# First batch's gate exponential moved behind the last gelu, and one query transfer issued by SyncE alone

## The chip, the cores and the metric

The kernel runs on one core of a Trainium2 chip. A core has five engines that each run their own list of instructions: TensorE (PE in the profile, with PEld for its weight loads), VectorE (DVE), ScalarE (ACT), GpSimd (POOL) and SyncE (SP), which here issues most transfers. The engines meet through semaphores that the kernel sets and waits for itself. Each engine runs its list in the order in which it is written, so an instruction that waits holds up everything behind it on that engine. The metric is the device time of one execution in microseconds (us), median of 3 runs.

## The reference

Input x has shape (16, 256, 256): 16 batches of 256 positions with 256 features. Two layers, each `x + s * silu(g)` on a layer-normed input:

- Layer 0: `s` is a diagonal complex recurrence (32 states) over the positions, and `g = proj2(gelu(proj1(xn)))` with 1024 hidden units.
- Layer 1: `s` is a latent attention of 16 heads (query 128 + 64 rotated parts, keys and values from a latent of 64, causal softmax, output product). `g` is a dense product plus a gated low-rank part: router logits to 8 experts, softmax, the best two renormalised to a gate, `mid = (x @ lora_A) * gate`, then `mid @ lora_B`.

```
xn = _layernorm(x);  s = L0_attn(xn);  g = silu(L0_ffn(xn));  x = x + s * g
xn = _layernorm(x);  s = L1_attn(xn);  g = silu(L1_ffn(xn));  x = x + s * g
```

## The kernel before

Layer 0 runs in 8 chunks of two batches. A loop over `g` from 0 to 69 (`L0_STEPS`) is written out once for each engine, 8 steps to a chunk: in step `g` PE computes one block of 128 hidden units (`l0_up`), ACT applies the gelu and a rounded copy (`l0_gelu`), DVE makes the rest of the split (`h_low`), and PE uses the block two steps later (`l0_down`). So block 63, the last gelu of all, is up in step 63 and down in step 65. Products are split in three parts (high and low halves), hence three matmuls for each.

The last steps of this loop already hold the start of layer 1 for batch 0. The ones that matter:

- `l1_gate(0)` on DVE is a generator that is advanced 4 stages in each step from 58. Its first half ends with the logits less their maximum, `ex` (semaphore `gsub`); then it idles for `GATE_REST` stages; its second half needs the exponential (`gx`) and ends with the gated parts in `ML` (`gated`): a difference, a sum, a reciprocal, a scaled gate, two products (lines 1489 to 1502).
- `gate_exp(0)` on ACT, line 997, is that exponential, in step 61, so between gelu 60 and gelu 61. ACT holds one set of function tables at a time: gelu and exp are in different sets, and the compiler places an `ACT_TABLE_LOAD` where the set changes. Tanh runs under either set without a load.
- `l1_tm(0)` on PE, line 661, turns the gated parts (two transposes), in step 64, ahead of `l0_down(62)`. Then come `l0_down(63)` and the first queries of layer 1.
- `l0_y(7, 1)` on PE, line 586, is the last recurrence output. It needs its bank freed by `states_out(7, 0)` on DVE, line 1375. `states_out(7, 1)` follows on DVE, then `h_low(63)`.

Layer 1 runs in steps `n`, ten units of attention scores to a batch (`ORDER`), all batches in one pipeline. The rotated queries of half h of batch b go this way: PE product (`l1_q`, odd u), DVE product with cosines and sines (`turn_queries`, line 1541), POOL sum (`queries_sum`, lines 1965 and 1966), then eight transfers of 64 KB that bring them to the layout of the score products (`place(b, h)`, line 416). For the latents, sixteen transfers (`spread(b)`, line 487) copy them four times over. SP issues these in the fixed order place(0,0), place(0,1), place(1,0), spread(0), place(1,1), spread(1), place(2,0), spread(2), place(2,1), and then, per batch, place, spread, place. Of place(0,0) and place(1,0), ACT issues half: heads 2 and 3. For place(1,0) that is in step n = 5, ahead of the exponentials `exps(4)`.

Two rules of the code tie later work to the transfers. First, `turn_queries` of DVE writes the buffer that an earlier transfer reads, so `turn_queries(1, 2)` waits until place(1,0) has landed, `turn_queries(2, 0)` for place(1,1), and `turn_queries(2, 2)` for place(2,0). Second, six PSUM banks go round in a ring (`shared_bank_order`), and a product may start when the user of the sixth place before it is done: the low-rank product of batch 2, `l1_lora(2)` on PE, takes the bank of the query block that `turn_queries(2, 2)` reads.

Of the kernel before, what the change touches and what calls it, by code (L numbers as in the profile page):

```python
# [54 lines left out]
Q0_AT = {}  # L55
KV_AT, GATE_AT, SCALE_AT, NORM_AT, YN_AT = 1, 2, 6, 0, 4
TURN_AT, TM_AT, TK_AT, LORA_AT, MISC_AT = 6, 6, 8, 8, (8, 9)
GATE_REST = 9
L0_STEPS = 70
RING = 6  # L60

# [116 lines left out]
def build(nc, x, consts, rows, vecs, w1t, w2t, b1c, bt, ct, nuth, wqn, wkbt, wqr, wkva, wvbt, wo,  # L178
          baset, lorab, loraa, routert, out):
    ctx = ExitStack()  # L180
    with ctx:
        SEM = {name: ctx.enter_context(nc.semaphore(name)) for name in SEMAPHORES}

        def sb(name, shape, dt=F32, where=ctx):
# [103 lines left out]
                                                                         w=2, j=2, n=8, g=2)  # L288
# [134 lines left out]
        def _(e):  # L423
            w = Waits(e, SEM)
# [67 lines left out]
            for n in range(STEPS + 2):  # L492
                b, m = n // UNITS, n % UNITS
                for u in Q0_AT.get(n - 2, ()):
                    if u % 4 == 3:
                        place(e, w, 0, u // 4)
                c, i = divmod(n - 2, UNITS)
                if 0 <= c < NB - 1:
                    for u in queries_at(c + 1, i):
                        if u % 4 == 3:  # L500
                            place(e, w, c + 1, u // 4, range(2 if c == 0 and u == 3 else 4))
                if n == 5:
                    spread(0)
                if n == 9:
                    spread(1)
                if m == SCALE_AT and 0 < b < NB - 1:
                    spread(b + 1)
                for qt in range(2):
                    if (d := due("C", n - 1, qt)) is not None:
                        k = 2 * d + qt  # L510
                        w.wait_ge("oc", k + 1)
                        e.dma_start(out[:, k * D:(k + 1) * D], fo[qt][:, :]).then_inc(SEM[f"out{qt}"], 16)
# [4 lines left out]
        def _(e):  # L517
            w = Waits(e, SEM)
# [254 lines left out]
            for g in range(L0_STEPS):  # L773
                if g == 56:
                    w.wait_ge("woh", 4)
                    w.wait_ge("wol", 4)
                    l1_turn(0, wbank)
                if g == 57:
                    l1_misc(0, 0, wbank)
                if g == 59:  # L780
                    w.wait_ge("mi", 1)
                    l1_misc(0, 1, wbank)
                if g == 64:
                    w.wait_ge("mi", 2)
                    l1_tm(0, wbank)
                if g == 66:
                    w.wait_ge("mt", 1)
                    w.wait_ge("mtl", 1)
                    l1_tk(0, wbank)
                if g < 8 * NC:  # L790
                    l0_up(g // 8, g % 8)
                if g in (5, 12, 20, 28, 36, 44, 52, 60):
                    c = (5, 12, 20, 28, 36, 44, 52, 60).index(g)
                    l0_bu(c)
                if g in (10, 14, 22, 30, 38, 46, 54, 62):
                    c = (10, 14, 22, 30, 38, 46, 54, 62).index(g)
                    l0_y(c, 0)
                if g == 21:
                    w_nope(0, 0)
                if g == 25:  # L800
                    w_nope(0, 1)
                if g == 28:
                    w_nope(1, 0)
                if g == 30:
                    w_nope(1, 1)
                if g == 38:
                    w_o(0, 0)
                if g == 46:
                    w_o(0, 1)
                if g == 51:  # L810
                    w_o(1, 0)
                if g == 53:
                    w_o(1, 1)
                c, r = divmod(g - 6, 8)
                if r == 0 and 0 <= c < NC - 1:
                    l0_turn(c + 1, 1)
                c, r = divmod(g - 4, 8)
                if r == 0 and 0 <= c < NC - 1:
                    l0_turn(c + 1, 0)
                if 0 <= g - 2 < 8 * NC:  # L820
                    l0_down((g - 2) // 8, (g - 2) % 8)
                if g == 65:
                    l1_q(0, 1)
                if g == 66:
                    l1_q(0, 3)
                if g in (11, 16, 23, 31, 39, 47, 55, 63):
                    c = (11, 16, 23, 31, 39, 47, 55, 63).index(g)
                    l0_y(c, 1)
# [14 lines left out]
            for n in range(STEPS):  # L843
                b, m = n // UNITS, n % UNITS
# [35 lines left out]
        def _(e):  # L880
            w = Waits(e, SEM)
# [185 lines left out]
            for g in range(L0_STEPS):  # L1067
                c, r = divmod(g - 10, 8)
                if r == 0 and 0 <= c < NC:
                    l0_tanh(c, 0)  # L1070
                c, r = divmod(g - 10, 8)
# [3 lines left out]
                    misc(0, 0, wbank)  # L1075
                if g == 59:
                    misc(0, 1, wbank)
                if g == 61:
                    gate_exp(0)
                if g == 3:  # L1080
                    b_high()
# [47 lines left out]
                c, r = divmod(g - 4, 8)  # L1129
                if r == 0 and 0 <= c < NC - 1:  # L1130
                    x_high(c + 1, 0)
                c, r = divmod(g - 6, 8)
# [14 lines left out]

            for n in range(STEPS):
                b, m = n // UNITS, n % UNITS
                if n == 5:  # L1150
                    place(e, w, 1, 0, (2, 3))
                c, i = b, m
                if 0 <= c < NB - 1 and i == TM_AT:
                    mids(c + 1, jof("tm", c + 1))
                c, i = b, m
                if 0 <= c < NB - 2 and i == TURN_AT:
                    y_high(c + 2, jof("ty", c + 2))
                c, i = divmod(n - 1, UNITS)
                if 0 <= c < NB - 1 and i == TK_AT:
                    keys(c + 1, jof("tk", c + 1))  # L1160
                for u in Q0_AT.get(n - 1, ()):
                    if u % 2 == 0:
                        queries(0, u)
                c, i = divmod(n - 1, UNITS)
                if 0 <= c < NB - 1:
                    for u in queries_at(c + 1, i):
                        if u % 2 == 0:
                            queries(c + 1, u)
                c, i = divmod(n - 1, UNITS)
                if 0 <= c < NB - 1 and i == LORA_AT:  # L1170
                    gate_tanh(c + 1)
                if m == YN_AT and b + 2 < NB:
                    normed(b + 2)
                for qt in range(2):
                    if (d := due("L", n, qt)) is not None:
                        latents(d, qt)
                if m == SCALE_AT and b + 1 < NB:
                    weighed(b + 1)
                c, i = divmod(n - 1, UNITS)
                if 0 <= c < NB - 2 and i in MISC_AT:  # L1180
                    t = MISC_AT.index(i)
                    misc(c + 2, t, jof("mi", 2 * (c + 2) + t))
                if 0 <= n - 1 < TOTAL:
                    exps(n - 1)
                c, i = divmod(n - 1, UNITS)
                if 0 <= c < NB - 1 and i == GATE_AT:
                    gate_exp(c + 1)

        @block.vector
        def _(e):  # L1190
            w = Waits(e, SEM)
# [268 lines left out]
            def l1_gate(b):  # L1460
# [21 lines left out]
                for t in range(2):  # L1482
                    j = e.tensor_scalar(ex[:, t, :, :], LR[:, t, 0:4:2, :], top[:, t, 0:1], None, ALU.subtract)
                j.then_inc(SEM["gsub"], 1)
                for _ in range(GATE_REST):
                    yield
                G = ex[:, :, 0, :]
                w.wait_ge("gx", b + 1)
# [684 lines left out]
```

## Time and profile before

| what | value |
|---|---|
| median of 3 runs | 803.28 us (803.16 to 805.17) |
| profiled execution, own time | 803.25 us |
| its span in the profile | 801.4 us |
| PE busy | 781.8 us, 98% |
| DVE busy | 699.8 us, 87% |
| ACT busy | 523.6 us, 65% |
| POOL busy | 466.3 us, 58% |

The profiled execution lies 1.85 us above its span (time around the program) and 0.03 us below the median, so a microsecond of the span is a microsecond of the time. Layer 0 takes the stretch up to about 245 us of the span. The change touches 229 to 244 us (end of layer 0) and 273 us on (SP's queue).

### The profile page before, as it was taken

How to read it: one execution, taken by the hardware profiler on the slowest of the kernel's cores; microseconds unless marked ns; L12 is line 12 of the kernel's file. 1: busy time of each engine (PE TensorE's matmuls, PEld its weight loads, DVE VectorE, ACT ScalarE, POOL GpSimd, SP SyncE). 2: the span in 40 equal slices, each digit the busy share in tenths (PEclk: the TensorE clock that was granted, in tenths of full speed). 3: DMA queues.
4: the chain of work that ended last, by engine and by line, in shares of the span. 5: the costliest groups of instructions: out<-in, count | busy, mean ns of one | idle time of the engine just before them, and what ended most of it. 6: DMA issues, size and time to landing. Idle time of an engine off the chain costs nothing.

```text
span 801.4 us, 23023 instructions
## 1 busy us (share of the span) xinstructions
PE 781.8 (98%) x7912; PEld 716.3 (89%) x7912; DVE 699.8 (87%) x2647; ACT 523.6 (65%) x1612; POOL 466.3 (58%) x1245
## 2 busy tenths in 40 slices
PE   7999999999999999999999999999999999999978
PEld 5988999888889889899998999899999998999957
DVE  6898787887788899999898999999999899998885
ACT  4554455455563787777767777677777777777672
POOL 6833022022334686775868668686776867769653
PEclk9999999999999999999999999999999999999999
DMA  8610011000001322232222322223222222322210
GB/s 304 243 32 4 1 67 67 1 1 1 2 10 35 55 45 44 53 58 46 51 39 47 57 52 51 38 45 58 51 54 37 46 48 54 59 38 47 44 40 29
DMA packets 101333, 41.15 MB, mean 51 GB/s; under 512 B 91744, under 2 KB 98400, under 8 KB 100576
## 3 DMA queue, kind: packets, MB, share of 16 engines
q1 hardware_dynamic: 98896, 38.89, 21.8%
q8 instruction: 63, 1.03, 0.6%
q10 hardware_dynamic: 2320, 0.79, 0.4%
q14 instruction: 54, 0.44, 0.2%
HBM read 14.47 MB, written 4.19 MB: 23 GB/s over the span
## 4 chain that ended last, share of the span: by engine, by line
PE 82%; DVE 6%; POOL 5%; SPq 3%; issue 2%; ACT 1%; DMA 1%; ACTq 0%; POOLq 0%; DVEq 0%
PE bank L522 57%; PE bank L728 10%; PE bank L750 8%; PE bank L721 2%; POOL SM L1972 2%; PE bank L586 1%; SPq L416 1%; SPq L487 1%; POOL par L1811 1%; PE bank L596 1%; DVE PT L1593 1%; PE bank L636 1%; DVE SM L1570 1%; PE bank L539 1%; POOL QA L1965 1%
## 5 line engine op out<-in xcount | busy, mean ns | idle before, releaser
L1019 ACT ACTIVATE SM<-SM,stb 128x32 f32<-128x32 f32 (+7 forms) x512 | 206.1, 404 | 65.9 <-DVE stb L1570 61.4
L1972 POOL TENSOR_SCALAR SM<-SM,stb 128x32 f32<-128x32 f32 (+7 forms) x512 | 195.0, 400 | 78.8 <-DVE stb L1577 77.3
L522 PE MATMUL bank<-yh,wq_lo 128*128 128x256 f32 x512 | 150.5, 294 | 0.0
L522 PE MATMUL bank<-yh,wq_hi 128*128 128x256 f32 x512 | 144.7, 283 | 0.0
L522 PE MATMUL bank<-yl,wq_hi 128*128 128x256 f32 x512 | 144.5, 282 | 0.0
L728 PE MATMUL bank<-KT,QT 128*128 128x192 f32 (+4 forms) x640 | 121.1, 328 | 3.1 <-DVE stb L1570 3.1
L1570 DVE CUSTOM_DVE_ANT_0 SM<-bank,CONST 128x224 f32<-128x224 f32 (+3 forms) x320 | 97.0, 346 | 22.1 <-PE bank L728 19.5
L728 PEld LDWEIGHTS bank<-KT,QT 128*128 128x128 f32 x640 | 97.5, 190 | 6.8 <-DVE stb L1570 5.1
L1593 DVE STREAM_TRANSPOSE PT<-SM 128x128 f32<-128x128 f32 (+2 forms) x232 | 99.5, 460 | 3.0 <-PE bank L750 2.7
L522 PEld LDWEIGHTS bank<-yh,wq_lo 128*128 128x128 f32 x512 | 97.1, 190 | 1.4
L522 PEld LDWEIGHTS bank<-yh,wq_hi 128*128 128x128 f32 x512 | 97.0, 190 | 0.0
L522 PEld LDWEIGHTS bank<-yl,wq_hi 128*128 128x128 f32 x512 | 97.0, 189 | 0.0
L1019 ACT ACTIVATION_READ_ACCUMULATOR SM<-SM,stb 128x1 f32 x512 | 96.1, 188 | 0.0
L904 ACT ACTIVATE hs<-bank,B 128x512 f32<-128x512 f32 x64 | 43.9, 686 | 74.0 <-PE bank L522 68.5
L1965 POOL TENSOR_TENSOR QA<-QA 128x256 f32<-128x256 f32 x62 | 46.6, 752 | 64.0 <-DVE QA L1541 64.0
L1541 DVE TENSOR_TENSOR QA<-bank,TR 128x512 f32<-128x512 f32 x124 | 79.3, 681 | 0.5 <-DMA QT<-QA 0.3
L991 ACT ACTIVATE QT<-bank 64x512 f32<-64x512 f32 x128 | 75.3, 588 | 6.5 <-PE bank L522 5.0
L522 PE MATMUL bank<-woe_hi,ol 128*128 128x256 f32 x256 | 75.4, 295 | 0.6 <-DVE ol L1615 0.6
L522 PE MATMUL bank<-w2h,hl 128*128 128x256 f32 x256 | 74.3, 290 | 0.0
L522 PE MATMUL bank<-w2l,hh 128*128 128x256 f32 x256 | 72.4, 283 | 0.0
L522 PE MATMUL bank<-w2h,hh 128*128 128x256 f32 x256 | 72.3, 283 | 0.0
L522 PE MATMUL bank<-woe_hi,oh 128*128 128x256 f32 x256 | 72.1, 282 | 0.0
(218 smaller groups left out, 2080.7 us busy)
## 6 DMA issues: line engine op xcount, KB each, us to landing
QT<-QA SPq DMA_DIRECT2D x240, 64.0 KB, 2.1
PT<-KV SPq DMA_DIRECT2D x256, 16.0 KB, 1.8
out<-fo SPq DMA_DIRECT2D x32, 128.0 KB, 2.0
X<-in_x SPq DMA_DIRECT2D x7, 512.0 KB, 10.7
stage<-in_wqn SPq DMA_DIRECT2D x2, 1024.0 KB, 9.8
stage<-in_wo SPq DMA_DIRECT2D x2, 1024.0 KB, 5.0
stage<-in_w1t SPq DMA_DIRECT2D x4, 256.0 KB, 5.4
stage<-in_w2t SPq DMA_DIRECT2D x2, 512.0 KB, 6.3
```

What stands on the lines that cost most here:

```text
L522: i = e.matmul(dst, a, b, start=(first and j == 0), stop=(last and j == 2), skip_group_check=skip)
L721: j = e.matmul(sbank[n % 2][32 * i:32 * i + 32, at:to], KT[b % 3][:, p, 32 * kb:32 * kb + 32], Q[:, :, kb:3, i, :], start=True, stop=True)
L728: j = e.matmul(sbank[n % 2][:, at], Q[:, q, :, :].rearrange("p h c -> p (h c)"), KT[b % 3][:, p, 0:32 * q + 32], start=True, stop=True)
L750: j = e.matmul(sums[64 * half:64 * half + 64, :, 32 * q:32 * end], C[rows_, kb // 2, at], PT[rows_, 2 * half:2 * half + 2, kb, q:end, :], ...
L904: e.activation(hs[g % 2][:, :], fbank[g % 2][:, :], ACT.Gelu, bias=B1[:, g % 8:g % 8 + 1]).then_inc(SEM["gelu"], 1)
L991: i = e.activation(QT[r, (2 * b + g // 2) % 3, p, :, g % 2:4:2, :].rearrange("p n j c -> p j n c"), src[r, :, :, :], ACT.Copy)
L1019: i = e.activation(M[:, at], M[:, at], ACT.Exp, bias=S[:, 0, j:j + 1], scale=-1.0, accum_out=S[:, 1, j:j + 1])
L1541: i = e.tensor_tensor(A[:, part, :, :, g % 2, :], src, TR[:, part, :].rearrange("p (n c) -> p n c", n=8).unsqueeze(1).broadcast_to([128, 2 ...
L1570: i = e.tensor_tensor_reduce(M[:, at], bk[:, at], mask[:, 224 - 32 * q:256], 1.0, 3e38, ALU.add, ALU.min, S[:, 0, j:j + 1])
L1593: return e.transpose(PT[:, slot, 0:k, q:q + some, :].rearrange("p k q c -> p q k c"), src)
L1965: e.tensor_tensor(A[:, 0, 0, :, :], A[:, 0, 0, :, :], A[:, 1, 1, :, :], ALU.subtract)
L1972: i = e.tensor_scalar(P[:, at], P[:, at], S[:, 2, j:j + 1], 1.0, ALU.mult, ALU.mult)
```

## The change

Four edits. `gate_exp(0)` moves on ACT from step 61 to step 64, behind gelu 63. The second half of `l1_gate(0)` on DVE starts after 22 idle stages instead of 9, for the first batch alone, which is step 64 instead of step 60. `l1_tm(0)` on PE moves from step 64 to step 65, so behind `l0_down(62)` and ahead of `l0_down(63)`. All eight transfers of place(1,0) are issued by SP; ACT issues none of them.

```diff
-GATE_REST = 9
+GATE_REST, FIRST_REST = 9, 22
@@ sync
-                            place(e, w, c + 1, u // 4, range(2 if c == 0 and u == 3 else 4))
+                            place(e, w, c + 1, u // 4)
@@ tensor
-                if g == 64:
+                if g == 65:
                     w.wait_ge("mi", 2)
                     l1_tm(0, wbank)
@@ scalar
-                if g == 61:
+                if g == 64:
                     gate_exp(0)
...
-                if n == 5:
-                    place(e, w, 1, 0, (2, 3))
@@ vector, l1_gate
-                for _ in range(GATE_REST):
+                for _ in range(GATE_REST if b else FIRST_REST):
                     yield
```

On DVE, from the end of the last recurrence on: `hl` is `h_low`, `xn<-bank` is `states_out`, `lg`, `lv` and `ML` are the gate. Before:

```order
L1489 TENSOR_TENSOR lg<-lg 128x2x8
L1491 TENSOR_REDUCE lv<-lg 128x2
L1336 TENSOR_TENSOR hl0<-hs0,hh0 128x512
L1368 TENSOR_TENSOR xn1<-xn1,VEC0 128x512
L1494 RECIPROCAL lv<-lv 128x2
L1496 SCALAR_TENSOR_TENSOR lg<-lg,lv 128x2x8
L1502 TENSOR_TENSOR ML<-ML,lg 128x128 x2
L1336 TENSOR_TENSOR hl1<-hs1,hh1 128x512
```

The same place of DVE after the change, from `states_out(7, 0)` on (lines after the edit are two lower):

```order
L1373 TENSOR_TENSOR xn1<-bank,xn1 128x512
L1334 TENSOR_TENSOR hl2<-hs0,hh2 128x512
L1366 TENSOR_TENSOR xn1<-xn1,VEC0 128x512
L1373 TENSOR_TENSOR xn1<-bank,xn1 128x512
L1334 TENSOR_TENSOR hl0<-hs1,hh0 128x512
L1487 TENSOR_TENSOR lg<-lg 128x2x8
L1489 TENSOR_REDUCE lv<-lg 128x2
L1492 RECIPROCAL lv<-lv 128x2
L1494 SCALAR_TENSOR_TENSOR lg<-lg,lv 128x2x8
L1500 TENSOR_TENSOR ML<-ML,lg 128x128 x2
```

The six gate instructions stood ahead of the first `states_out` of the last chunk; they now stand behind the second one and behind `h_low(63)`, in one piece.

On SP, the issues of the first batches (`QT` is what place fills, `PT<-KV` is spread). Before:

```order
L416 DMA QT<-QA 32x8x64 x4
L416 DMA QT<-PT 32x8x64 x8
L416 DMA QT<-QA 32x8x64 x4
L487 DMA PT<-KV0 32x2x64 x16
L416 DMA QT<-QA 32x8x64 x8
L487 DMA PT<-KV1 32x2x64 x16
L416 DMA QT<-QA 32x8x64 x8
```

After:

```order
L416 DMA QT<-QA 32x8x64 x4
L416 DMA QT<-PT 32x8x64 x8
L416 DMA QT<-QA 32x8x64 x8
L487 DMA PT<-KV0 32x2x64 x16
L416 DMA QT<-QA 32x8x64 x8
L487 DMA PT<-KV1 32x2x64 x16
L416 DMA QT<-QA 32x8x64 x8
```

The third row, place(1,0), has eight issues instead of four. Both spreads and the next two places stand behind it.

## Rows read from the trace of the kernel before

**Rows 1.** Page, part 1: busy us, share of the span and instructions of each engine

```profile
PE 781.8 (98%) x7912; PEld 716.3 (89%) x7912; DVE 699.8 (87%) x2647; ACT 523.6 (65%) x1612; POOL 466.3 (58%) x1245
```

**Rows 2.** Busy time by stretch, most of layer 1: us, then engines in the row's order

```profile
300.00:750.00 450.00, 450.00 (x5368) 420.62 (x5353) 417.69 (x1841) 332.71 (x1178) 321.99 (x843) 1.00 0.27 49
```

**Rows 3.** Timeline, PE, end of layer 0: start, us, what, [idle before <-releaser]

```profile
240.77 1.10 PE L586 MATMUL bank<-RR,Z 128*128 128x256 f32 x4 [0.85 <-DVE xn L1375]
241.71 0.38 PE L661 MATMUL bank<-CONST,ML 128*128 128x128 f32 x2
241.85 0.36 PE L522 MATMUL bank<-w2h,hl 128*128 128x256 f32 x1
...
243.37 0.36 PE L522 MATMUL bank<-w2h,hl 128*128 128x256 f32 x1
```

**Rows 4.** Timeline, DVE, end of layer 0

```profile
234.12 0.17 DVE L1489 TENSOR_TENSOR lg<-lg 128x16 f32<-128x16 f32 x1
...
234.53 0.69 DVE L1336 TENSOR_TENSOR hl<-hs,hh 128x512 fp32r<-128x512 f32 x1
...
235.74 0.16 DVE L1494 RECIPROCAL lv<-lv 128x2 f32<-128x2 f32 x1
...
236.15 0.49 DVE L1502 TENSOR_TENSOR ML<-ML,lg 128x128 f32<-128x128 f32 x2
236.56 0.68 DVE L1336 TENSOR_TENSOR hl<-hs,hh 128x512 fp32r<-128x512 f32 x1
...
239.93 0.69 DVE L1375 TENSOR_TENSOR xn<-bank,xn 128x512 f32<-128x512 f32 x1
...
241.93 0.69 DVE L1375 TENSOR_TENSOR xn<-bank,xn 128x512 f32<-128x512 f32 x1
242.53 0.69 DVE L1336 TENSOR_TENSOR hl<-hs,hh 128x512 fp32r<-128x512 f32 x1
```

**Rows 5.** Timeline, ACT: table loads, gate exponential, copy of gelu 63

```profile
229.22 1.28 ACT L997 ACT_TABLE_LOAD   x1
230.51 0.23 ACT L997 ACTIVATE lg<-lg 128x32 f32<-128x32 f32 x1
...
239.25 0.63 ACT L908 ACTIVATE hh<-hs 128x512 fp32r<-128x512 f32 x1
...
262.59 1.28 ACT L1019 ACT_TABLE_LOAD   x1
```

**Rows 6.** Timeline, SP: issues from place(1,0) to place(2,0); us is the issuing time

```profile
273.22 2.67 SPq L416 DMA_DIRECT2D QT<-QA  x4
275.94 10.22 SPq L487 DMA_DIRECT2D PT<-KV  x16
286.79 5.76 SPq L416 DMA_DIRECT2D QT<-QA  x8
292.79 11.10 SPq L487 DMA_DIRECT2D PT<-KV  x16
303.99 6.30 SPq L416 DMA_DIRECT2D QT<-QA  x8
```

**Rows 7.** Waits of SP from 326 to 340 us: us in total, times, longest

```profile
SPq L416 <- POOL QA L1966: 8.4, 1, 8.4
```

**Rows 8.** Timeline, DVE: a reciprocal, and turn_queries(1,2), (2,0) and (2,2)

```profile
277.56 0.18 DVE L1577 RECIPROCAL stb<-stb 128x3 f32<-128x3 f32 x1 [0.30 <-ACT SM L1019]
...
280.84 1.27 DVE L1541 TENSOR_TENSOR QA<-bank,TR 128x512 f32<-128x512 f32 x2
...
296.15 1.28 DVE L1541 TENSOR_TENSOR QA<-bank,TR 128x512 f32<-128x512 f32 x2
...
311.91 1.29 DVE L1541 TENSOR_TENSOR QA<-bank,TR 128x512 f32<-128x512 f32 x2 [0.32 <-DMA QT<-QA]
```

**Rows 9.** Timeline, ACT: the exponentials behind ACT's part of place(1,0)

```profile
276.18 0.40 ACT L1019 ACTIVATE SM<-SM,stb 128x128 f32<-128x128 f32 x1 [3.97 <-issue]
```

**Rows 10.** Timeline, PE: first matmuls of l1_lora(1) and l1_lora(2)

```profile
278.81 0.35 PE L522 MATMUL bank<-wm_hi,yl 128*128 128x256 f32 x1 [0.40 <-issue]
...
314.18 0.28 PE L522 MATMUL bank<-wm_hi,yl 128*128 128x256 f32 x1
```

## The prediction

> **What bounds the kernel now.** I read the page's busy times first, then the stretches, then PE's waits, and last the timelines of the engines that PE waits for. PE is busy 781.8 of 801.4 us [rows 1], and from 300 to 750 us it has no idle time at all [rows 2]. So a microsecond that PE loses or gains before 300 us reaches the end, unless a later event sets PE's time anyway. What an engine beside PE gains counts only where PE waits for it. In the stretches that the change touches there are three such places: PE's wait of 0.85 us for `states_out(7, 0)` on DVE ahead of `l0_y(7, 1)` [rows 3], a pause of 0.40 us ahead of `l1_lora(1)` [rows 10], and, on DVE, the wait of 0.32 us for the transfer of place(2,0) [rows 8]. The last is the one to keep in mind: it says that SP's queue is already late for DVE there.
>
> **Gate and exponential, at the end of layer 0.** The gate's second half leaves two slots of DVE: from 234.12 to 234.53 and from 235.74 to 236.56, 0.41 + 0.82 = 1.23 us [rows 4]. `states_out(7, 0)`, at 239.93, stands behind both and comes up to 1.23 us earlier. PE waited 0.85 us for it, so that wait goes and `l0_y(7, 1)` starts at 240.77 - 0.85 = 239.92 [rows 3]. From its start to the next PE instruction are 0.94 us (240.77 to 241.71), and `l0_down(62)` takes 1.52 us (241.85 to 243.37) [rows 3]. In the new order it follows directly: PE would be through with it at 239.92 + 0.94 + 1.52 = 242.38, and asks for the gated parts.
>
> Are they there? `states_out(7, 1)` starts 1.16 us after `l0_y(7, 1)` (241.93 less 240.77), so at 241.08. `h_low(63)` follows 0.60 us later (242.53 less 241.93), the gate another 0.60 us later, at 242.28 [rows 3, 4]. Its slots are 1.23 us, and its last product runs 0.08 us beyond its slot (236.15 + 0.49 less 236.56) [rows 4]: the gated parts are done at 243.59. PE started 0.15 us after the DVE instruction it waited for (240.77 against 239.93 + 0.69), so the transposes start at 243.74. They take 0.14 us, and `l0_down(63)` begins at 243.88 instead of 243.37 [rows 3]. So a new wait of 1.36 us (243.74 less 242.38) takes the place of the 0.85 us, and PE comes out 0.5 us later. Behind the waiting transposes stand `l0_down(63)`, the queries and all of layer 1; nothing before 262 us lets PE make it up, since it runs without a wait.
>
> The exponential itself is in time: the copy of gelu 63 ends at 239.25 + 0.63 = 239.88, then 1.28 us of table load and 0.23 us of exponential [rows 5], about 241.45 with the gaps, ahead of the 242.28 at which DVE asks for it. What it pushes back on ACT, the scaling of batch 0's latents, is needed by PE only after `l0_down(63)` and a query block. The Trainium skill (ScalarE: Activation LUTs, What ACT_TABLE_LOAD costs) counts 1283 ns of load and about 1380 ns of drain, 2.66 us for a change of set. The load agrees with the row; of a drain the trace shows nothing, since the exponential starts 0.01 us after the load's end. By the page's figure the exponential would end at about 242.8, and the sum would be 0.5 us higher.
>
> Bounds for this part: -0.85 us, if the gated parts were ready when PE asks, and +0.8 us, if the gate's chain with its waits is a quarter longer than 1.23 us. I take +0.5 us, what the rows give directly.
>
> Two table loads go with it: the one back to gelu and the one at 262.59 [rows 5]. The first lay where ACT would have waited for PE's next block. After the second, exponentials start 1.28 us earlier, but PE has no wait from 262 us until the scores of step 5, and DVE waits for PE there. I count nothing for either; without that cover each would be worth up to 1.28 us.
>
> **ACT without the four transfers.** ACT stood still for 3.97 us before `exps(4)` [rows 9]. Without it, the exponentials follow DVE's maxima directly, DVE's wait of 0.30 us for them [rows 8] goes, and the 0.40 us of PE ahead of `l1_lora(1)` shrink with it [rows 10], since the low halves of the gated parts stand behind that reciprocal on DVE. That is worth 0.3 us to PE (bounds 0 and 0.4).
>
> **SP with eight.** Four issues took 2.67 us, so eight take 5.34, and place(1,0) ends at 278.56 instead of 275.89 [rows 6]. Other eights took 5.76 and 6.30 us; I go by the pace of this place and keep 6.30 us as the upper end. Does place(1,0) itself come late? DVE was released at 311.91, that is 1.62 us after SP had finished place(2,0) (303.99 + 6.30) [rows 6, 8]. By this, place(1,0) has landed at 280.18, and `turn_queries(1, 2)` asks at 280.84 or 0.3 us earlier [rows 8]: no wait, or 0.6 us with 6.30 us of issuing.
>
> Behind it SP has spread(0), place(1,1), spread(1) and place(2,0), and only one gap: spread(0) ended at 286.16 and place(1,1) began at 286.79, 0.63 us [rows 6]. So 2.67 - 0.63 = 2.04 us of delay go on to place(1,1) and, with no gap behind that (292.79 + 11.10 = 303.89 against 303.99), to place(2,0). Place(1,1) would land at 286.79 + 5.76 + 1.62 + 2.04 = 296.2 us, when `turn_queries(2, 0)` asks at 296.15: about even, and the 0.3 us gained above may be spent there [rows 6, 8]. Place(2,0) is the one that bites: DVE waited for it already. Now `turn_queries(2, 2)` starts at 313.95 instead of 311.91 and frees its bank at 315.24 instead of 313.20. `l1_lora(2)` on PE, which takes that bank, stood at 314.18, with 0.98 us to spare [rows 8, 10]. With the 0.1 us or so from DVE to PE it starts at 315.3: PE loses 1.1 us. Whatever DVE or PE gain between 273 and 311 us is lost in this wait, since its end is set by SP; so the 0.3 us count nothing here. The same transfers do not bite again: SP waits 8.4 us for POOL between 326 and 340 us [rows 7], where the delay ends.
>
> Bounds for the SP part: -0.3 us (no new wait, ACT's gain kept) and +2.1 us (eight issues in 6.30: a delay of 3.0 us).
>
> **Sum.** +0.5 and +1.1 us make +1.6 us on the profiled execution's 803.25 us, so 804.8 us. That execution is 0.03 us below the median, so the figure stands for the median too. A difference under 0.3% (2.4 us) can't be told from no change here; the forecast lies inside.
>
> **Rivals.**
> 1. SP keeps up: the issuing in one queue is quicker than 0.67 us each, or place(2,0) finds its time. For it: with the 0.98 us to spare at `l1_lora(2)`, half of the delay is harmless [rows 10]. Against: DVE's wait at 311.91 shows no reserve on SP's side. Then +0.5 - 0.3 = +0.2 us, 803.5 us. The Trainium skill (DMA: Bandwidth & Descriptors, Issuing engines are not separate DMA queues) speaks for this: starting transfers from several engines saves only the sequencer's time, usually small beside the transfer. By that rule nothing is lost in giving all eight to SP, 803.5 us; the trace disagrees, with 2.67 us for issuing four and 1.62 us from the last issue's end to DVE's release.
> 2. The gate comes off the path: PE doesn't wait for the gated parts, as its time between the two is longer than I take it or DVE's chain shorter. For it: 0.85 us of real wait vanish. Against: the chain is all in single durations from rows, and 1.36 us have to go. With SP harmless too: -0.85 - 0.3 = -1.15 us, 802.1 us.
> 3. Slower: SP falls behind by 3 us. If the eight issues take 6.30 us, as for place(2,0), the delay is 6.30 - 2.67 - 0.63 = 3.0 us, `turn_queries(2, 2)` starts at 314.9, and `l1_lora(2)` at 316.3: 2.1 us lost at that one place. With the gate's part at its upper end, 0.8 us, +2.9 us, 806.1 us. It decides from a delay of about 2.9 us on. Against: four took 2.67 us at this very place.
>
> **How the numbers follow.** Chances: forecast 0.56 (own range 804.0 to 805.8), rival 1 0.20, rival 2 0.11, rival 3 0.13. Slower by over 0.3%: nearly all of that in rival 3 (0.10) and the forecast's upper tail (0.02), 0.12. Faster by over 0.3%: only if rival 2 is twice its size, 0.03. Within 0.3%: 0.85. The range goes from 802.4, which leaves out rival 2's lower half, to 806.0, which leaves out about half of rival 3.
>
> **What would show it.** In the profile after: no wait of PE ahead of the last recurrence product, and one of 1.2 to 1.5 us ahead of the two transposes of the gated parts; one table load for the exponential, none at the first softmax; eight issues of place(1,0) in 5.3 to 5.8 us, spread(0) directly behind; `turn_queries(2, 2)` waiting about 2.3 us for the transfer, and PE about 1.1 us ahead of `l1_lora(2)`. I am wrong if the transposes find their data ready, if SP has a gap ahead of place(2,0), or if PE waits in a later batch for a place that the delay reached.

## The result, and the profile after

| kernel | median, us | runs | ratio to before, 95% interval |
|---|---|---|---|
| before (beside the changed kernel) | 803.26 | 22 | |
| changed | 804.96 (803.61 to 807.55) | 22 | 1.0018 [1.0010, 1.0026] |
| changed, measured again later (before 802.94, 35 runs) | 804.53 (803.96 to 807.92) | 12 | 1.0023 [1.0011, 1.0035] |

The change costs 1.6 to 1.7 us of the median, and both intervals leave out 1.000. The first profile of the changed kernel is of its quickest execution, 803.61 us with a span of 801.8 us; the second has a span of 804.6 us. Both are read here.

The first two readings are the page's busy times (part 1) and the long stretch of layer 1. In the first profile PE is still the bound, without idle time from 300 to 750 us [rows 1, 2]; ACT has two table loads less.

```profile
PE 782.8 (98%) x7912; PEld 716.2 (89%) x7912; DVE 699.4 (87%) x2647; ACT 521.0 (65%) x1610; POOL 466.9 (58%) x1245
```

```profile
300.00:750.00 450.00, 450.00 (x5367) 420.60 (x5352) 417.02 (x1840) 332.43 (x1177) 320.64 (x842) 1.00 0.27 49
```

**A zero for comparing.** Profiles differ by up to 2.5 us in when they reach the end of layer 0. So positions are compared below as counted from the start of `l0_y(7, 0)` of the same profile, the last recurrence product ahead of the edited lines of PE. The edits take work of ACT and DVE away from just ahead of this point [rows 4, 5], but PE does not feel it: from the recurrence product before it to `l0_y(7, 0)` are 22.91 to 22.93 us in all twelve profiles. In the kernel before it starts at 234.65, and `l1_lora(3)`, the last mark used, at 348.10:

```profile
234.65 1.03 PE L586 MATMUL bank<-RR,Z 128*128 128x256 f32 x4
...
348.10 0.28 PE L522 MATMUL bank<-wm_hi,yl 128*128 128x256 f32 x1
```

PE of the changed kernel, first profile (line numbers past 1149 are 2 lower than before): `l0_y(7, 0)`, `l0_y(7, 1)`, the turn of the gated parts, `l0_down(63)`, `l1_lora(1)`, the first value product, `l1_lora(2)`, `l1_lora(3)`.

```profile
234.15 1.03 PE L586 MATMUL bank<-RR,Z 128*128 128x256 f32 x4
...
239.26 1.02 PE L586 MATMUL bank<-RR,Z 128*128 128x256 f32 x4
...
242.99 0.41 PE L661 MATMUL bank<-CONST,ML 128*128 128x128 f32 x2 [1.28 <-DVE ML L1500]
243.15 0.36 PE L522 MATMUL bank<-w2h,hl 128*128 128x256 f32 x1
...
278.14 0.35 PE L522 MATMUL bank<-wm_hi,yl 128*128 128x256 f32 x1
...
298.43 3.81 PE L750 MATMUL bank<-PT 32*64 32x512 f32 x96 [1.09 <-DVE PT L1591]
...
314.19 0.36 PE L522 MATMUL bank<-wm_hi,yl 128*128 128x256 f32 x1
...
348.20 0.28 PE L522 MATMUL bank<-wm_hi,yl 128*128 128x256 f32 x1
```

The wait of 0.85 us for `states_out` is gone [rows 3]; 1.28 us for the gated parts stand in its place. The 0.40 us ahead of `l1_lora(1)` are gone too [rows 10]. At `l1_lora(3)` PE is (348.20 - 234.15) - (348.10 - 234.65) = 0.60 us behind.

DVE and ACT show where the 1.28 us come from: the second recurrence output (240.33), the low half of gelu 63 (240.93, not shown), then the gate's second half from 241.53 to 242.35 + 0.49 = 242.84 [rows 4]. ACT's exponential ended at 240.93, 0.6 us ahead of the gate [rows 5].

```profile
238.18 0.69 DVE L1373 TENSOR_TENSOR xn<-bank,xn 128x512 f32<-128x512 f32 x1
...
240.33 0.69 DVE L1373 TENSOR_TENSOR xn<-bank,xn 128x512 f32<-128x512 f32 x1 [0.26 <-PE bank L586]
...
241.53 0.17 DVE L1487 TENSOR_TENSOR lg<-lg 128x16 f32<-128x16 f32 x1
...
242.35 0.49 DVE L1500 TENSOR_TENSOR ML<-ML,lg 128x128 f32<-128x128 f32 x2
```

```profile
238.75 0.63 ACT L908 ACTIVATE hh<-hs 128x512 fp32r<-128x512 f32 x1
239.40 1.28 ACT L997 ACT_TABLE_LOAD   x1
240.70 0.23 ACT L997 ACTIVATE lg<-lg 128x32 f32<-128x32 f32 x1
```

SP's queue, first profile (start, issuing time, count), answers to [rows 6]:

```profile
272.94 5.17 SPq L416 DMA_DIRECT2D QT<-QA  x8
278.15 11.10 SPq L487 DMA_DIRECT2D PT<-KV  x16
289.35 5.16 SPq L416 DMA_DIRECT2D QT<-QA  x8
294.74 11.14 SPq L487 DMA_DIRECT2D PT<-KV  x16
305.98 5.16 SPq L416 DMA_DIRECT2D QT<-QA  x8
```

Whether SP is late is seen beside POOL, whose sums (line 1964, before line 1966) make the data that a place sends. Before, the last sums for place(1,1) and place(2,0):

```profile
286.03 0.74 POOL L1966 TENSOR_TENSOR QA<-QA 128x256 f32<-128x256 f32 x1
...
302.87 0.73 POOL L1966 TENSOR_TENSOR QA<-QA 128x256 f32<-128x256 f32 x1
```

and in the changed kernel:

```profile
285.36 0.72 POOL L1964 TENSOR_TENSOR QA<-QA 128x256 f32<-128x256 f32 x1
...
302.02 0.77 POOL L1964 TENSOR_TENSOR QA<-QA 128x256 f32<-128x256 f32 x1
```

Before, SP began place(1,1) 0.02 us after its sums (286.79 less 286.77) and place(2,0) 0.39 us after (303.99 less 303.60). After, it begins 3.27 us (289.35 less 286.08) and 3.19 us (305.98 less 302.79) late. DVE then waits for both [rows 8]:

```profile
296.13 1.29 DVE L1539 TENSOR_TENSOR QA<-bank,TR 128x512 f32<-128x512 f32 x2 [0.58 <-DMA QT<-QA]
...
312.76 1.29 DVE L1539 TENSOR_TENSOR QA<-bank,TR 128x512 f32<-128x512 f32 x2 [1.00 <-DMA QT<-QA]
```

PE's position against the kernel before, in us (+ is later), at the marks that the experiments use; all from first matmuls in PE's timelines:

| kernel | keys of batch 0 (246) | lora(1) (279) | values (298) | lora(2) (314) | lora(3) (348) |
|---|---|---|---|---|---|
| changed | +0.29 | -0.17 | +0.48 | +0.51 | +0.60 |
| changed, again | +0.39 | -0.08 | +0.11 | +1.26 | +1.34 |
| 1 gate alone | +0.29 | +0.21 | +0.22 | +0.22 | +0.22 |
| 2 place alone | -0.01 | -0.48 | +0.37 | +0.93 | +1.00 |
| 3 later turn | -0.88 | -1.27 | -0.44 | +0.31 | +0.39 |
| 4 spreads later | +0.30 | -0.08 | +0.18 | +0.52 | +0.52 |
| 6 later turn, place shared | -0.89 | -0.89 | -0.89 | -0.88 | -0.88 |
| 7 the same, one head on ACT | -0.88 | -1.27 | -1.28 | -1.28 | -1.28 |
| 7 once more | -0.88 | -1.27 | -1.28 | -1.27 | -1.18 |
| 8 one head, behind exps(4) | -0.89 | -1.27 | -1.29 | -0.92 | -0.82 |
| before, again | -0.02 | -0.02 | -0.03 | -0.03 | -0.03 |

The last row says what the measure is worth where no transfer sets PE's time: two profiles of the kernel before agree within 0.03 us at every mark. Those of the changed kernel differ by 0.1 us at the first two marks and by 0.75 us at the last two, so there one profile does not stand for the kernel.

### The profile page after: what moved, and what is told of

Read it like the earlier page. It is cut to its first block, busy times and chain, and to the rows that moved or that the text cites. A ratio compares the mean times of both kernels' runs of the same rounds, so it can differ in the third digit from the quotient of the medians.

```text
span 801.8 us, 23020 instructions
## 1 busy us (share of the span) xinstructions
PE 782.8 (98%) x7912; PEld 716.2 (89%) x7912; DVE 699.4 (87%) x2647; ACT 521.0 (65%) x1610; POOL 466.9 (58%) x1245
## 4 chain that ended last, share of the span: by engine, by line
PE 86%; SPq 4%; DVE 3%; issue 2%; POOL 1%; ACT 1%; DMA 1%; POOLq 0%; DVEq 0%; ACTq 0%
PE bank L522 59%; PE bank L728 11%; PE bank L750 8%; PE bank L721 3%; SPq L487 2%; SPq L416 2%; PE bank L586 1%; POOL par L1809 1%; PE bank L596 1%; PE bank L636 1%; PE bank L539 1%; DMA QT<-QA 1%; PE bank L610 1%; PE bank L661 0%; DVE PT L1591 0%
```

## Experiments

Runs 1 to 4 were timed together (before 802.96 us, 33 runs), then runs 5 to 8 on the same chip (before 802.94 us, 35 runs), then 9 and 10 on another (before 803.23 us, 23 runs). Diffs are against the changed kernel.

**1. The gate's edits alone.**

```diff
-place(e, w, c + 1, u // 4)
+place(e, w, c + 1, u // 4, range(2 if c == 0 and u == 3 else 4))
+                if n == 5:                      # ACT
+                    place(e, w, 1, 0, (2, 3))
```

> The gate's three edits alone; place(1,0) is split between SP and ACT as before. Theory (the two parts cost separately): PE still waits about 1.3 us ahead of the two transposes of the gated parts and no longer the 0.85 us ahead of the last recurrence product, so PE is 0.3 us late at the first queries; one table load fewer at the first softmax gives nothing; SP issues four and four, so there is no new wait of DVE for place(1,1) and place(2,0) at 296 and 312 us, and ACT's stop of 3.97 us stays. Time 803.6 us against 803.3 us before. Rival A (the gate is the whole loss): 805 us, as the changed kernel. Rival B (SP is the whole loss, the gate even gains): 803.0 us or less.

Measured: 803.38 us, ratio 1.0001 [0.9991, 1.0011]; PE +0.29 us at the keys and +0.22 at `l1_lora(3)`. The wait for the gated parts is the same 1.28 us:

```profile
242.91 0.41 PE L661 MATMUL bank<-CONST,ML 128*128 128x128 f32 x2 [1.28 <-DVE ML L1502]
```

The gate costs 0.2 to 0.3 us of PE, on its own not to be told from nothing in the median.

**2. SP's eight issues alone.**

```diff
-GATE_REST, FIRST_REST = 9, 22
+GATE_REST = 9
...
-                if g == 65:   # PE: l1_tm(0)
+                if g == 64:
...
-                if g == 64:   # ACT: gate_exp(0)
+                if g == 61:
...
-                for _ in range(GATE_REST if b else FIRST_REST):
+                for _ in range(GATE_REST):
```

> place(1,0) by SP alone; the gate as before. Theory: ACT's stop before the exponentials of step 4 goes and PE gains 0.4 us at the low-rank product of batch 1; then DVE waits about 0.6 us for place(1,1) and about 1 us (0.3 before) for place(2,0), where the gain is lost and 0.3 to 1 us more. Time 803.6 to 804.5 us. Rival A (the gate is the whole loss): 803.3 us or less, no wait of DVE over 0.4 us for these transfers. Rival B (SP is the whole loss): 805 us.

Measured: 805.05 us, ratio 1.0025 [1.0012, 1.0038]. PE is 0.48 us ahead at `l1_lora(1)`, as ACT no longer stands, then loses 0.85 us at the first values and 0.56 us at `l1_lora(2)`: +1.00. So most of the change's loss is SP's.

**3. The turn of the gated parts behind `l0_down(63)` of the same step, the rest as changed.**

```diff
-                if g == 65:
-                    w.wait_ge("mi", 2)
-                    l1_tm(0, wbank)
...
+                if g == 65:
+                    w.wait_ge("mi", 2)
+                    l1_tm(0, wbank)
```

> The changed kernel, with the two transposes of the gated parts on PE one block later: behind l0_down(63) instead of ahead of it. Theory: the wait of 1.3 us is only a wait for DVE's gate, so with 1.4 us of other work ahead the wait goes and PE is 1.2 to 1.3 us earlier at the first queries than in the changed kernel; as SP's queue sets the time of turn_queries at 296 and 312 us from the same events, shifted with the rest, most of it is kept: 803.7 us against 805.0 us. Rival (what is gained before 245 us is given back at the keys' transposes, which wait for the copies of the gated parts in the same bank): a new wait of about 1 us ahead of them at 246 us, 805 us.

Measured: 803.65 us, ratio 1.0011 [0.9999, 1.0024], as the theory had it; that is 0.69 us above the kernel before, where the changed kernel lies 1.6 to 1.7 us above it. The wait is gone (the turn starts at 243.27 without one), and PE is 0.88 us ahead at the keys, 1.27 at `l1_lora(1)`; the rival's wait at the keys did not come. From there to `l1_lora(2)` PE loses 1.58 us, about as much as in run 2 (1.41 us), and stands at +0.31. PE's profile, the turn and `l1_lora(2)`, then SP's place(1,0) and place(2,0):

```profile
243.27 0.38 PE L661 MATMUL bank<-CONST,ML 128*128 128x128 f32 x2
...
313.99 0.35 PE L522 MATMUL bank<-wm_hi,yl 128*128 128x256 f32 x1
```

```profile
271.85 5.16 SPq L416 DMA_DIRECT2D QT<-QA  x8
...
304.93 6.02 SPq L416 DMA_DIRECT2D QT<-QA  x8
```

SP's late transfers set PE's place here, but they move with what PE gains at the end of layer 0, since SP starts place(1,0) when the queries are ready. Counted from `l0_y(7, 0)`, place(1,0) begins at 37.70 us (38.57 before, 38.88 in the second profile of the changed kernel, run 5). Place(2,0) took about as long as in that profile (6.02 and 6.17 us), and its end and `l1_lora(2)` come 0.94 and 0.95 us earlier than there. So most of the 1.27 us gained at the keys against that profile (-0.88 and +0.39) is kept, with SP's delay on top. Against the first profile of the changed kernel only 0.20 us are left, because place(2,0) took 5.16 us there.

**4. spread(1) behind place(2,0), spread(2) behind place(2,1).**

```diff
-                if n == 9:
+                if n == 15:
                     spread(1)
-                if m == SCALE_AT and 0 < b < NB - 1:
+                if m == (9 if b == 1 else SCALE_AT) and 0 < b < NB - 1:
```

> The changed kernel, with spread(1) on SP behind place(2,0) instead of ahead of it, and spread(2) behind place(2,1). Theory: place(2,0) no longer stands behind 16 other issues, DVE's wait at 312 us goes (1.0 us, and the 0.3 us of before too), place(1,1) and its wait of 0.6 us at 296 us stay as they are: PE's loss after 296 us goes from about 0.1 us or more to none; time 804.0 to 804.6 us against 805.0 us. Rival A (SP's delay is hidden at 312 us anyway): the same 805.0 us. Rival B (the later spreads come late for the weighted sums of batch 1 and 2): PE waits there for the transfers, 805.5 us or more.

Measured: 805.05 us, ratio 1.0025 [1.0015, 1.0034]; PE +0.52 at `l1_lora(3)`. Place(2,0) now begins at 304.51, 0.03 us after its sums, and the trace lists no wait of DVE for a transfer. But place(1,1) still stands behind spread(0): `turn_queries(2, 0)` starts at 297.30, 1.62 us after the last issue of place(1,1), and PE loses 0.26 us at the values. A further 0.34 us goes between the values and `l1_lora(2)`. It lies in the score products at 303.75, which take 1.78 us up to the next product, against 1.45 in the changed kernel (302.57); runs 2 and 3 wait 0.2 us for DVE in the same products. What delays them in run 4 is not shown. The edit takes SP's second delay away and does not bring the time back; the median is no better than the changed kernel's.

**5. The changed kernel again, for a second profile.**

> The changed kernel a second time, for a second profile. The first profile came from the quickest of its 22 runs, and there SP issued the eight transfers of place(2,0) in 5.16 us; where the same eight took 6.0 to 6.3 us, one single issue among them had taken 1.5 to 1.8 us in place of 0.6. Theory (SP is late for its own data): place(1,1) again starts about 3 us after POOL has the queries ready and place(2,0) 2.5 to 3.5 us after (before: 0.02 and 0.39 us); counted from l0_y(7, 0), PE stands 0.6 us behind the kernel before at l1_lora(3) if all issues are quick, 1.2 to 1.6 us if one of place(2,0) is slow; median 804.4 to 805.2 against 803.0. Rival (the first profile was simply lucky somewhere else, and SP's lateness does not bind): the loss at l1_lora(3) is 0.3 us, the gate's alone, whatever the issues take.

Measured: 804.53 us, +1.34 us at `l1_lora(3)`, as expected with a slow issue. DVE's `turn_queries(2, 2)`, then PE's `l1_lora(2)`:

```profile
313.58 1.29 DVE L1539 TENSOR_TENSOR QA<-bank,TR 128x512 f32<-128x512 f32 x2 [1.64 <-DMA QT<-QA]
```

```profile
315.01 0.35 PE L522 MATMUL bank<-wm_hi,yl 128*128 128x256 f32 x1 [0.69 <-DVE QA L1539]
```

This is the predicted wait at the predicted place, 0.69 us of the forecast 1.1. The eight issues ahead of it took 6.17 us, against 5.16 in the first profile:

```profile
305.79 6.17 SPq L416 DMA_DIRECT2D QT<-QA  x8
```

**6. The best of both: the later turn of run 3, place(1,0) shared with ACT as before.**

> Gate edits of the change, but PE's turn of the gated parts another place later, behind l0_down(63); place(1,0) shared by SP and ACT as before. Theory (the gate's loss is the new wait for the parts, and with place shared SP is in time): the wait ahead of the turn goes, PE is 0.9 us ahead of the kernel before at the keys of batch 0, and since place(1,0) starts when POOL is ready, all that SP does moves with it, so that the 0.9 us are still there at l1_lora(3): 802.0 to 802.3 against 803.0. Rival (SP's transfers hold PE between 290 and 315 us whatever comes before): ahead by 0.9 us at 245 us, by 0.3 or less at l1_lora(3): 802.7 to 803.2.

Measured: 802.46 us, ratio 0.9995 [0.9982, 1.0008]. PE is 0.88 us ahead from the keys to `l1_lora(3)`, at every mark: with SP in time, the gain at the end of layer 0 is kept whole. The rival, that the transfers hold PE whatever comes before, is out.

**7. A dose: ACT issues one head of place(1,0), SP three.** The diff is against run 6.

```diff
-range(2 if c == 0 and u == 3 else 4)
+range(3 if c == 0 and u == 3 else 4)
-                    place(e, w, 1, 0, (2, 3))
+                    place(e, w, 1, 0, (3,))
```

> As the run with place(1,0) shared, but ACT issues one head of place(1,0) (two transfers) and SP three (six). A dose between four issues on SP and eight. Theory (a threshold: SP's delay is 1.34 us less the 0.63 us gap, 0.7 us; place(1,1) has some 1.9 us of reserve, and l1_lora(2) 0.98): place(1,1) starts 0.7 us after POOL is ready, DVE waits about 1 us at turn_queries(2, 2), PE waits for neither; PE at l1_lora(3) is 0.9 to 1.1 us ahead of the kernel before, 802.0 to 802.3. Rival (in proportion: each issue that moves to SP costs PE; eight cost 1.2 to 1.3 us beside four, in the run with the later turn): half of that, ahead by only 0.3 us, 802.6 to 802.9.

Measured: 802.58 us, ratio 1.0003 [0.9991, 1.0014]; PE 1.28 us ahead. SP and PE:

```profile
272.16 3.87 SPq L416 DMA_DIRECT2D QT<-QA  x6
...
286.79 5.59 SPq L416 DMA_DIRECT2D QT<-QA  x8
...
303.61 5.83 SPq L416 DMA_DIRECT2D QT<-QA  x8
```

```profile
277.36 0.36 PE L522 MATMUL bank<-wm_hi,yl 128*128 128x256 f32 x1
...
312.72 0.28 PE L522 MATMUL bank<-wm_hi,yl 128*128 128x256 f32 x1
```

Six issues cost PE nothing and bring all of ACT's gain (no pause ahead of `l1_lora(1)`), where eight cost 1.4 to 1.6 us from `l1_lora(1)` to `l1_lora(2)` in runs 2 and 3. So there is a threshold, not a price for each issue. It lies close to six: in run 10, the same kernel, SP's end already sets PE's place (last table of this section).

**8. The same head issued by ACT behind `exps(4)`.**

> As the last, but ACT issues its head behind exps(4) instead of ahead of it. Theory (ACT's issues cost only because exps(4) waited behind them): PE's pause of 0.40 us ahead of l1_lora(1) shrinks to 0.1 or nothing; place(1,0) lands at about the same time as when SP is through with its six; PE at l1_lora(3) 0.2 to 0.4 us ahead of the run with the head ahead of exps(4), if no later wait takes it: 801.8 to 802.2. Rival (the issues delay the later exponentials and the copies of banks instead): the 0.4 us turn up ahead of l1_lora(1) or a later product all the same, and the time is that of the run with the head ahead or 0.3 us more.

Measured: 802.14 us, ratio 0.9993 [0.9981, 1.0005]. Nothing more is gained at `l1_lora(1)`, as run 7 had already all of it, and 0.37 us is lost at `l1_lora(2)`, where PE waits for DVE and DVE 1.52 us for place(2,0). SP began place(1,0) at the same point as in run 7, but its five groups of issues up to the end of place(2,0) took 0.59 us more in sum (-0.15 to +0.29 us each). The theory's gain did not come. The loss is of the size that the rival gave for a later product, but PE loses it through place(2,0) and not through ACT's exponentials or copies, and the median is no higher than run 7's. Whether SP's slower pace is chance (run 10 took 0.26 us more in sum than run 7, with the same code) or comes of ACT's later issues, one profile can't tell.

**9. The kernel before against itself.**

> The kernel before, unchanged, against itself, for a second profile and for the size of a difference that means nothing. What is asked of it is the end of the run. In the first profile of the kernel before, PE waits 2.65 us for a transfer at 766.58 us of the span and goes on at full granted clock; in all nine profiles of the other kernels the granted clock falls to 0.5 for 3.4, 6.8 or 10.2 us just behind that same wait, and the stretch from l1_lora(3) to the end is 0.3, 2.3 or 3.5 us longer. Theory (the fall at the end is chance and no doing of the edits): here too it can show, with 0.3 us or more; the ratio is 1.000 within 0.0015. Rival (the edits bring it on): the stretch is again free of it, 449.5 to 449.6 us from l1_lora(3) to the end.

Measured: 803.08 us, ratio 0.9999 [0.9983, 1.0014]. The profile is again free of the fall of the clock at the end, which is the rival's answer; more on it in the last section.

**10. Run 7 once more.**

> The kernel with one head of place(1,0) on ACT and the later turn once more. Theory: PE at l1_lora(3) 1.0 to 1.3 us ahead of the kernel before, counted from l0_y(7, 0), and the median 0.4 to 1.2 us below it. Rival (the first profile was one of the lucky ones; SP's slow issue can hit this kernel too, as it did the changed one): ahead by only 0.2 to 0.6 us, with DVE waiting 1.5 us or more at turn_queries(2, 2).

Measured: 802.54 us, ratio 0.9984 [0.9967, 1.0000]; PE 1.27 us ahead at `l1_lora(2)`, 1.18 at `l1_lora(3)`. No interval shows runs 6 to 8 faster than the kernel before, but all four medians lie 0.4 to 0.8 us below it, and some 2 us below the changed kernel.

**What ties the SP runs together.** From the end of SP's last issue of place(2,0) to the start of `l1_lora(2)`, in us:

| kernel | end of issues | lora(2) | between |
|---|---|---|---|
| changed | 311.14 | 314.19 | 3.05 |
| changed, again | 311.96 | 315.01 | 3.05 |
| 2 place alone | 313.17 | 316.22 | 3.05 |
| 3 later turn | 310.95 | 313.99 | 3.04 |
| 8 one head, behind exps(4) | 309.61 | 312.65 | 3.04 |
| 10 one head, again | 308.51 | 311.56 | 3.05 |
| 7 one head | 309.44 | 312.72 | 3.28 |
| before | 310.29 | 314.18 | 3.89 |
| 1 gate alone | 309.79 | 313.82 | 4.03 |
| 6 later turn, place shared | 308.85 | 312.91 | 4.06 |
| 4 spreads later | 310.58 | 315.67 | 5.09 |

In six profiles the distance is 3.04 or 3.05 us, whatever came before: there SP sets PE's time one for one. Before, there were 3.89 - 3.05 = 0.84 us to spare. PE's place at `l1_lora(2)` is the later of two times, its own and SP's end plus 3.05. In the same six profiles, and in no other, PE falls back by another 0.07 to 0.10 us up to `l1_lora(3)`.

Place(1,1) follows the same rule. Before, its issues ended 3.60 us ahead of `turn_queries(2, 0)` (292.55 and 296.15); DVE starts 1.62 us after the last issue where it waits (296.13 less 294.51), so 1.98 us were to spare. Take how much later its issues end than before, counted from `l0_y(7, 0)`, less 1.98 and less PE's offset at `l1_lora(1)`: this gives 0.65 and 0.20 us for the two profiles of the changed kernel and 0.85, 0.84 and 0.26 for runs 2 to 4. PE lost 0.65, 0.19, 0.85, 0.83 and 0.26 us from `l1_lora(1)` to the values.

## Why the prediction was right

804.8 us were forecast with 804.0 to 805.8 as its own range; the medians are 804.96 and 804.53. Step by step:

- **The wait that goes and the wait that comes** are where they were put. The new wait is 1.28 us (forecast 1.36), the term +0.29 to +0.39 us (forecast +0.5). PE reached `l0_y(7, 1)` 0.16 us earlier than forecast (239.26, where 239.92 less the 0.50 us by which this profile starts earlier is 239.42). The row's 0.85 us count from the end of the matmul before, which lasts 0.28 us; without a wait the next one starts 0.12 us after its start, so 0.85 + 0.28 - 0.12 us went, not 0.85. DVE's chain behind it was 0.09 us shorter (3.58 us from `l0_y(7, 1)` to the gated parts, forecast 3.67). Run 3 shows the rest of the term's meaning: without the wait PE would be 0.88 us ahead.
- **The exponential was in time**, 0.6 us before DVE asked (forecast 0.8), and two table loads less brought nothing: PE's offset is +0.29 us at the keys and at `l1_lora(0)` alike, 255 us in.
- **ACT without its four issues** gave PE 0.46 to 0.47 us from the keys to `l1_lora(1)` in the changed kernel and run 2, just beyond the forecast's upper bound of 0.4, and 0.38 to 0.40 in runs 3, 4 and 7 (0.3 forecast). It was swallowed, as forecast, since it comes behind the start of place(1,0). Run 7 shows it kept where SP is in time.
- **SP's delay.** Eight issues took 5.17 us (forecast 5.34). Counted from `l0_y(7, 0)`, place(2,0) ended 1.35 us later than before in the first profile and 2.10 in the second. Of this 0.22 and 0.31 us are the gate's, as place(1,0) began that much later; SP's own part is 1.13 and 1.79 us, 1.86 in run 2 and 2.03 in run 3 (forecast 2.04). The reserve at `l1_lora(2)` was 0.84 us where I had 0.98 less 0.1. So PE is at 1.35 - 0.84 = 0.51 and 2.10 - 0.84 = 1.26 us there, as the timelines show it. The forecast of +1.6 us is 0.3 us above the second profile and 1.1 above the first: the mechanism is as forecast, the gate's term and SP's are somewhat large.
- **Where the step was off**: I had place(1,1) "about even", and only place(2,0) biting. In the first profile and in runs 2 and 3 place(1,1) cost 0.65 to 0.85 us at the value products of 298 us, in the second profile 0.19 us. Its issues ended 2.24 and 1.79 us late on SP's own account, not far from the 2.04 (spread(0) took longer than before, 11.10 and 10.65 us, but place(1,1) itself 5.16 in place of 5.76). What the sum of this place left at "may be spent there" is ACT's gain: DVE asks earlier by it and waits. This changes little of the sum, since the later wait takes in the earlier loss: in the first profile place(2,0) added 0.03 us to it. DVE's wait there was 1.00 and 1.64 us, not 2.3, as DVE was itself late by then, and PE's ahead of `l1_lora(2)` 0.69 us in the second profile and none in the first, not 1.1.
- **Rival 1**, that SP keeps up, fell: run 2 alone costs 2.1 us of the median. With it falls for this kernel the rule of the Trainium skill (DMA: Bandwidth & Descriptors, Issuing engines are not separate DMA queues) that the sequencer's time is usually small beside the transfer. The runs disagree: an issue took SP 0.65 us (5.17 us for eight), and six issues or eight are the difference between nothing and 1.4 us or more of PE (runs 7, 2 and 3). **Rival 2** fell with the 1.28 us. **Rival 3** needed 6.30 us for place(1,0); it took 5.17.

What stays open is the median's part that no path shows. The two profiles have 0.60 and 1.34 us in the path, the medians 1.70 and 1.59. The spans are accounted for: the first is 0.4 us above before's (0.50 earlier at the end of layer 0, 0.60 path, 0.28 in the stretch from `l1_lora(3)` to the end), the second 3.2 us (-0.43, +1.34, +2.27). But the 0.28 and 2.27 us are of the granted clock (below), not of the edits as far as I can show. The clock did not make the median's difference either: beside run 5, the executions with a mean granted clock of 0.998 have a median of 804.24 us (4) against 802.71 before (9), those with 0.995 804.46 (3) against 802.96 (14), 1.5 us both times. So a typical execution loses about 1.5 us, while the marks show 0.60 in the quickest one and 1.34 in another. What makes up the rest is not followed, and a part of the agreement between forecast and median may so be luck.

## What to carry to other kernels

Before moving issues from one engine to another, write down for each group of transfers in the receiving queue when its data are ready and when its issue starts; the gap between the two is the reserve, and a delay passes through until it is used up. Two issues more were free here and four cost over 1 us, so try a share before all. Ask of each gain whether it comes ahead of the point where the late queue starts or behind it. Behind it, it is lost as long as the transfer sets the time (ACT's 0.4 us, in the changed kernel and in runs 2 and 3). Ahead of it, the queue's start moves too: run 6 keeps its 0.88 us whole, and in run 3 they still count against SP's delay.

## What the hardware showed unasked

**One issue can take 1 us longer.** SP issues one transfer of a place in 0.6 us, but in eleven of the twelve profiles one of place(2,0) took 1.3 to 1.8 us. In the second profile of the changed kernel it is the issue at 307.07; the page of the transfer engines for 306 to 307 us has one packet of the queue "q8 instruction" beside it:

```profile
307.07 1.62 SPq L416 DMA_DIRECT2D QT<-QA  x1
```

```profile
q8 instruction: 1, 0.02, 8.7%
```

In the first profile the packet ran between 304 and 305 us, and the slow issue fell into spread(1), so that place(2,0) took 5.16 us:

```profile
304.90 0.98 SPq L487 DMA_DIRECT2D PT<-KV  x1
```

```profile
q8 instruction: 1, 0.02, 6.0%
```

By the trace's list of transfers the packet starts at 306.90 and takes 1.40 us in the second profile, and the issue ends 0.40 us after it (307.07 + 1.62 = 308.69 against 308.30); in the first it starts at 304.51 and takes 0.97 us, and the issue again ends 0.40 us after it (305.88 against 305.48). All twelve profiles have such a pair between 304 and 310 us. From 270 to 345 us they have 57 issues of more than 0.85 us, and 56 of them end 0.31 to 0.42 us after such a packet. One packet, at 285 to 290 us, falls into place(1,1) before and in runs 1, 6, 7, 8 and 10, but into spread(0) where SP issues all eight; there spread(0) takes longer and place(1,1) less. So SP seems to wait for its own instructions; no run was made to test that. For place(2,0) it makes 1.0 us of difference, and so, by the table of distances, the 0.75 us between the two profiles of the changed kernel.

**The clock at the end.** PE waits 2.3 to 2.9 us for a transfer some 35 us before the end, and in ten of the twelve profiles the granted clock falls from 1.0 to 0.5, the 1.2 GHz level, in the second half of that wait or within about 1 us behind it. The kernel before (second profile) and the changed one (second profile), PE's product behind that wait:

```profile
765.89 1.52 PE L721 MATMUL bank<-QT,KT 128*32 128x192 f32 x48 [2.41 <-DMA QT<-QA]
```

```profile
767.27 1.86 PE L721 MATMUL bank<-QT,KT 128*32 128x192 f32 x48 [2.42 <-DMA QT<-QA]
```

and the stretch from 768 to 772 us, busy times and then the granted clock (third from the right), in the same order:

```profile
768.00:772.00 4.00, 3.43 (x62) 2.02 (x70) 3.62 (x32) 3.27 (x19) 2.16 (x7) 1.00 0.00 0
```

```profile
768.00:772.00 4.00, 3.18 (x49) 2.49 (x45) 3.74 (x31) 2.31 (x14) 1.33 (x4) 0.54 0.02 4
```

The waits are equal, the clock is not. Its low spell lasted 3.4 us in the first profile of the changed kernel and in runs 1 to 4, 7 and 8, 6.8 us in the second profile, 10.2 us in runs 6 and 10, and the stretch from `l1_lora(3)` to the last product took 449.8 to 450.2, 451.8 and 453.0 to 453.1 us; 449.3 and 449.6 without a low spell. One kernel (runs 7 and 10) had 3.4 and 10.2 us, so its length is no property of the code. Both profiles of the kernel before were free of it, all ten of other kernels not. The mean granted clock of the other executions speaks for chance. Of the 89 executions of the kernel before that runs 1 to 10 are compared with, 7 have 0.992, which is 12 us or more at half clock (0.0075 x 803 x 2); the other low spells of the twelve profiles, near the start (up to 6.8 us) and after the last products (up to 3.7 us), never add up to more than 10.5 us. So the kernel before has long spells too, though no profile shows where.

The spell is worth up to 3.5 us, more than the whole change. Runs 6 to 8 and 10 show 0.8 to 1.3 us at PE's marks and only 0.4 to 0.8 us in their medians. At the same mean clock run 6 comes nearer to its 0.88 us: 801.79 us (2 executions) against 802.71 (9) at 0.998, 802.30 (3) against 802.96 (14) at 0.995. For the others this is not shown.

**A table load without a drain.** The exponential starts 0.02 us after the load's end (239.40 + 1.28 against 240.70). The Trainium skill (ScalarE: Activation LUTs, What ACT_TABLE_LOAD costs) adds some 1380 ns of drain to the load. The trace shows no such time on either side of it: the copy of gelu 63 ends 0.02 us ahead of the load (238.75 + 0.63 against 239.40).
